# Maxima added to the queries on VectorE, from one bank, and selector copies moved to the second stage

### What is the reference?

```python
attn = jnp.einsum('bhnd,bhmd->bhnm', q, k) * scale
attn = attn - diag_mask
attn = jax.nn.softmax(attn / temperature[0], axis=-1)
out = jnp.einsum('bhnm,bhmd->bhnd', attn, v)
```

```python
w_full = jnp.einsum('bsk,bske->bse', w, jax.nn.one_hot(top_idx, E, dtype=w.dtype))
y = y + y_e * w_full[..., e, None]
```

### What was edited?

The maxima are no longer added to the queries by TensorE. They are turned by `transpose` into one bank as bf16, and VectorE adds the turned maxima and the queries in one 128x1024 instruction that writes `q2_t`, in the unit's place `t` of the step. ScalarE's two copies of a unit are gone, and so are TensorE's two 128x512 matmuls that put the queries into the banks; the matmuls of zeros ahead of the turn rise by two. The selectors are copied in four instructions by ScalarE in the layer `sparse`, behind the squares of clip 1, and TensorE waits for them ahead of `ffn0`. VectorE takes the pieces of clip 1 (the turned tokens, the parts of queries and keys, the values) behind the third entry of a step's list instead of ahead of the first.

```diff
@@ -540,7 +540,6 @@
         LATER_STEP = {"tok": 5, "l1": 0}
 
         POWER_STEP = 9
-        SPREADS = [(0, 0, 4), (1, 0, 4), (1, 4, 8), (2, 0, 3), (2, 3, 6), (2, 6, 8), (3, 0, 4), (3, 4, 8), (3, 8, 12), (3, 12, 16)]
 
 
         STACKS = {
@@ -598,7 +597,9 @@
                 if st == "tok" and "p" in do and step >= POWER_STEP:
                     do["p"](step - POWER_STEP)
 
-                for name, *strip_no in ORDER[st][step % 4]:
+                for at, (name, *strip_no) in enumerate(ORDER[st][step % 4]):
+                    if at == 3 and "l" in do and 0 <= step - LATER_STEP[st] < len(LATER[st]):
+                        do["l"](lanes[1], LATER[st][step - LATER_STEP[st]])
 
                     k = step - LATE[name]
                     if name in do and 0 <= k < 4 * units:
@@ -675,6 +676,7 @@
                 if st == "ffn0":
                     pe.wait_ge(placed, PLACED)
                     pe.wait_ge(*set_v.at("late"))
+                    pe.wait_ge(*set_a.at("sel"))
                 for t in range(NT):
                     twice = L.ahead[:, src * NT + t, :, :] if st == "tok" else L.twice[:, t, :, :]
                     c = 512 * (t // 2) + P * (t % 2)
@@ -795,24 +797,19 @@
 
                 def turn_maxima(i):
 
-                    n, src, g = units[i]
-                    ps = [pair.take_one(pe, st, i, "t", m) for m in range(2)]
-                    keep_on(ps[0], BEFORE_MAXIMA.get((st, i), IN_UNIT[st]) - 2)
-                    if i == 0:
-                        pe.wait_ge(arranged[n][0], ARRANGED[st, 0] * 16 * 4)
-                    for m in range(2):
-                        pe.matmul(ps[m], identb[:, :], lanes[n].q[:, 2 * g + m, :], start=True, stop=False)
+                    ps = pair.take_one(pe, st, i, "t")
+                    keep_on(ps, BEFORE_MAXIMA.get((st, i), IN_UNIT[st]))
                     pe.wait_ge(*maxima_ready.at(st, i))
+                    ps = ps.bitcast(BF16)
                     for m in range(2):
                         for t in range(NT):
-                            mm = pe.matmul(ps[m][:, t * P:(t + 1) * P], mc_t[:, i % 2, t, m, :], identb[:, :], start=False, stop=t == NT - 1)
-                        mm.then_inc(*pair.fill(st, i, "t", m))
+                            mm = pe.transpose(ps[:, 512 * m + t * P:512 * m + (t + 1) * P], mc_t[:, i % 2, t, m, :], identb[:, :])
+                    mm.then_inc(*pair.fill(st, i, "t"))
 
                 def shifted(i, jt, h):
 
                     if jt == 0 and first(st, "e", 0, h):
-                        for m in range(2):
-                            pe.wait_ge(*pair.read(st, i, "t", m))
+                        pe.wait_ge(*pair.read(st, i, "t"))
                     ps = pair.take_one(pe, st, i, "e", jt, h)
                     pe.matmul(ps, key(i, h)[:, jt * P:(jt + 1) * P], query(i, h, True), start=True, stop=True)\
                         .then_inc(*pair.fill(st, i, "e", jt, h))
@@ -1354,17 +1351,14 @@
                     copy(power[:, :], ps[0:NST, P:P + NST])
                     finish(act, copy(power_t[:, :], ps[0:NST, 2 * P:2 * P + NST]), pair, "power", k)
                     act.nop().then_inc(*power_ready.inc(k + 1))
-                elif k - DOUBLINGS < len(SPREADS):
-                    which, a, b = SPREADS[k - DOUBLINGS]
-                    if which == 0:
-                        i = copy(sel0[:, :, :].rearrange("p a (j d) -> p (a j) d", j=2), sel8s[:, 0:4].unsqueeze(2).broadcast_to([P, 4, 64]))
-                    elif which == 3:
-                        i = copy(sel3[:, a:b, :], sel16s[:, a:b].unsqueeze(2).broadcast_to([P, b - a, P]))
-                    else:
-                        i = copy((sel1 if which == 1 else sel2)[:, a:b, :],
-                                 sel8s[:, a:b].unsqueeze(2).broadcast_to([P, b - a, P if which == 1 else HID]))
-                    if k - DOUBLINGS + 1 == len(SPREADS):
-                        i.then_inc(*set_a.inc("sel"))
+
+            def spread_selectors():
+
+
+                copy(sel0[:, :, :].rearrange("p a (j d) -> p (a j) d", j=2), sel8s[:, 0:4].unsqueeze(2).broadcast_to([P, 4, 64]))
+                copy(sel1[:, :, :], sel8s[:, :].unsqueeze(2).broadcast_to([P, 8, P]))
+                copy(sel2[:, :, :], sel8s[:, :].unsqueeze(2).broadcast_to([P, 8, HID]))
+                copy(sel3[:, :, :], sel16s[:, :].unsqueeze(2).broadcast_to([P, 16, P])).then_inc(*set_a.inc("sel"))
 
             def layernorm_sums(L):
 
@@ -1440,9 +1434,6 @@
                 def shift(i):
 
 
-                    for m in range(2):
-                        act.wait_ge(*pair.filled(st, i, "t", m))
-                        copy(q2_t[:, i % 2, m, :], pair.view_one(st, i, "t", m)).then_inc(*pair.free(st, i, "t", m))
                     if st == "l1":
                         n, _, g = units[i]
                         S, mine = lanes[n].small, slice(4 * g, 4 * g + 4)
@@ -1587,6 +1578,7 @@
                         i = act.activation(L.hid[:, 7, t * P:(t + 1) * P], L.hid[:, 6, t * P:(t + 1) * P], ACT.Square,
                                            accum_out=L.stat[:, 0, t:t + 1])
                     i.then_inc(*act_rsp.inc(st, n, "square"))
+                    spread_selectors()
                 yield
                 act.wait_ge(*act_req.at(st, n, "soft"))
                 for t in range(NT):
@@ -2066,7 +2058,6 @@
 
 
                 dve.wait_ge(placed, PLACED)
-                dve.wait_ge(*set_a.at("sel"))
                 dve.wait_ge(*set_p.at("cleared"))
                 dve.wait_ge(doubled, DOUBLES)
                 start(dve.tensor_tensor(l3_bqs[:, :], l3_b[:, 0:1], l3_qscale[:, :], ALU.mult))
@@ -2199,6 +2190,17 @@
                         step(dve.tensor_tensor(left, neg, parts[0], ALU.subtract))
                         finish(dve, dve.tensor_tensor(parts[2], left, parts[1], ALU.subtract), maxima_ready, st, i)
 
+                def shift(i):
+
+                    n, src, g = units[i]
+                    dve.wait_ge(*pair.filled(st, i, "t"))
+                    if i == 0:
+                        dve.wait_ge(arranged[n][0], ARRANGED[st, 0] * 16 * 4)
+                    if i >= 2:
+                        dve.wait_ge(*pair.filled(st, i - 2, "e", 3, last(st, "e", 3)))
+                    ps = pair.view_one(st, i, "t").bitcast(BF16).rearrange("p (m c) -> p m c", m=2)
+                    finish(dve, dve.tensor_tensor(q2_t[:, i % 2, :, :], ps, lanes[n].q[:, 2 * g:2 * g + 2, :], ALU.add), pair, st, i, "t")
+
                 def own_part(i):
 
 
@@ -2264,7 +2266,7 @@
                     elif j == 5:
                         next(begun[0])
 
-                run_schedule(st, dict(h=lambda L, what: later(st, L, what), m=maxima,
+                run_schedule(st, dict(l=lambda L, what: later(st, L, what), m=maxima, t=shift,
                                       c=own_part, s=normalise, n=next_stage))
                 attended(lanes[1])
                 advanced(begun[1], to - 1)
```

### What does the profiler show before the change?

One profiled execution on the slowest core, in us unless ns is written; L12 is line 12 of the kernel. 1 busy time (PEld: TensorE's weight loads), 2 busy tenths in 40 slices (PEclk: granted clock), 3 DMA queues, 4 the chain that ended last, 5 costly groups with the idle time before them and its releaser, 6 DMA issues.

```text
span 590.2 us, 8577 instructions; the slowest of 8 cores (582.6 to 590.2 us)
## 1 busy us (share of the span) xinstructions
PE 508.2 (86%) x2999; PEld 216.3 (37%) x2999; DVE 400.6 (68%) x1132; ACT 294.0 (50%) x678; POOL 72.4 (12%) x78
## 2 busy tenths in 40 slices
PE   8999999996979987898998779786778899787993
PEld 4533323232534541353222323333555422354321
DVE  7787899875569573469995457545555887657466
ACT  2798789885141414233778280611652442443640
POOL 6133000000160410060000001120001000100001
PEclk9879999998899997896999999978879799996998
DMA  8634767400000000044000000000000000000000
GB/s 217 177 99 113 205 77 95 109 1 2 0 1 1 1 1 1 0 108 107 1 2 1 1 1 0 2 0 2 1 0 2 1 1 1 1 0 2 0 1 18
DMA packets 21685, 19.96 MB, mean 34 GB/s; under 512 B 8811, under 2 KB 20843, under 8 KB 21259
## 3 DMA queue, kind: packets, MB, share of 16 engines
q1 hardware_dynamic: 21643, 19.42, 14.4%
HBM read 12.90 MB, written 6.51 MB: 33 GB/s over the span
## 4 chain that ended last, share of the span: by engine, by line
PE 45%; DVE 18%; ACT 8%; issue 3%; POOL 2%; DVEq 0%; POOLq 0%; ACTq 0%
PE pair L509 9%; DVE neg_t L2181 4%; PE pair L642 4%; PE pair L523 3%; PE heads_bank L1168 2%; PE heads_bank L1290 2%; PE pair L1078 2%; ACT prob_t L1514 2%; PE heads_bank L1172 2%; ACT arena L1718 2%; PE heads_bank L1195 2%; PE pair L1033 1%; PE heads_bank L829 1%; PE pair L681 1%; ACT arena L1325 1%
## 5 line engine op out<-in xcount | busy, mean ns | idle before, releaser
L2181 DVE TENSOR_REDUCE neg_t<-pair 128x1 f32<-128x512 f32 x167 | 106.5, 685 | 11.9 <-PE pair L793 8.8
L1438 ACT ACTIVATE prob_t<-pair 128x512 f32<-128x512 f32 x160 | 87.7, 610 | 12.9 <-PE pair L817 11.3
L1794 POOL TENSOR_TENSOR stat<-stat,minus_half 128x4 f32<-128x4 f32 (+1 forms) x24 | 27.1, 1130 | 450.1 <-DVE stat L2097 377.0
L642 PE MATMUL pair<-zeros_t 128*128 128x512 bf16 x264 | 66.1, 399 | 3.2 <-DVE neg_t L2181 2.5
L509 PE MATMUL pair<-xt,w_parts 64*128 64x512 f32 (+2 forms) x204 | 57.9, 686 | 7.9 <-ACT arena L1658 3.9
L2353 DVE TENSOR_TENSOR arena<-arena,pair 128x1024 f32<-128x1024 f32 (+1 forms) x38 | 44.5, 1190 | 25.8 <-PE pair L1078 24.7
L829 PE MATMUL heads_bank<-prob_t,arena 128*9 128x512 f32 x384 | 50.2, 595 | 4.0 <-ACT prob_t L1438 4.0
L817 PE MATMUL pair<-q_t,arena 64*128 64x512 bf16 x160 | 50.6, 383 | 2.9 <-ACT q_t L1325 0.6
L793 PE MATMUL pair<-arena 64*128 64x512 bf16 x140 | 43.5, 388 | 2.7 <-ACT prob_t L1438 2.0
L1325 ACT ACTIVATE xt<-pair 128x256 f32<-128x256 f32 x18 | 6.9, 385 | 71.4 <-PE pair L681 71.4
L642 PEld LDWEIGHTS pair<-zeros_t 128*128 128x128 bf16 x264 | 25.0, 101 | 34.9 <-issue 9.6
(11 more groups left out here) (414 smaller groups left out, 925.6 us busy)
## 6 DMA issues: line engine op xcount, KB each, us to landing
arena<-spread_rows SPq DMA_DIRECT2D x20, 192.0 KB, 3.6
skew<-kern SPq DMA_DIRECT2D x1, 2264.0 KB, 25.2
w_parts<-in_split SPq DMA_DIRECT2D x2, 1024.0 KB, 8.2
whole<-in_whole SPq DMA_DIRECT2D x1, 1866.5 KB, 10.4
spread_rows<-ahead SPq DMA_DIRECT2D x14, 128.0 KB, 2.6
scan_t<-skew SPq DMA_DIRECT2D x1, 1224.0 KB, 7.0
spread_rows<-ahead SPq DMA_DIRECT2D x6, 192.0 KB, 3.1
w_parts<-in_split SPq DMA_DIRECT2D x1, 960.0 KB, 10.4
```

The costliest lines, as they stand in the source:

```text
L642: pe.matmul(bank[:, 0:512], zeros_t[:, 0:P], zeros_t[:, :], start=True, stop=True)
L1438: act.activation(pb, pair.view_one(st, i, "e", jt, h), ACT.Exp).then_inc(*pair.free(st, i, "e", jt, h))
L1794: finish(pool, pool.tensor_tensor(L.stat[:, 3, a:b], L.stat[:, 2, a:b], minus_half[:, a:b], ALU.pow), rstd_ready, st, L.n, tag)
L2181: dve.tensor_reduce(neg_t[:, b, it, h:h + 1], ps, AX.X, ALU.max, negate=True).then_inc(*pair.free(st, i, "m", it, h))
```

### How long did it take before?

| | before |
|---|---|
| median of 3 runs (lowest to highest) | 589.08 us (588.56 to 592.24) |
| the profiled execution | 592.36 us, span of its slowest core 590.2 us |
| TensorE matmul busy | 508.2 us (86%), 2999 instructions |
| VectorE busy | 400.6 us (68%) |
| ScalarE busy | 294.0 us (50%) |
| GpSimd busy | 72.4 us (12%) |
| mean granted TensorE clock of the slowest core | 0.927 |
| row maxima (VectorE, 128x512 each) | 167, 106.5 us busy |
| exponentials (ScalarE, 128x512 each) | 160 and 32, 87.7 and 19.5 us busy |

### Did it help?

Change in run time: +0.54%.

The kernel after takes 592.87 us against 589.24 us, medians of 20 runs each; the ratio is 1.0054, 95% interval 1.0042 to 1.0066, so it is slower by about 3.2 us.

A forecast was written before the change was run, and what follows sets the result against it. No engine alone set the pace before; VectorE would after. Middle units +2.4 us, second attention +1.5, about 2 given back, selector copies nothing: about +2 us, so 591 us, between 583 and 599 us.

The forecast's parts named there:

- what gives back 2 us in all: Whole kernel: relief of ScalarE, one bank fewer a unit and later pieces of clip 1 give back about 2 us.
- The addition: VectorE, per bank: one 128x1024 addition, priced from the f32 row of 1219 ns, adds 1.22 us.
- the middle units of the first attention: First attention, six of eight units: VectorE sets the pace, each unit about 0.4 us longer, +2.4 us in all.
- The second attention: Second attention: VectorE goes from 47.86 us of 55 to 52.74, put at +1.5 us.
- The selector copies: ScalarE: the copies meet 8.98 us of idle time and cost nothing.
- The forecast's strongest case for a gain: Middle units: ScalarE's copies set pace, addition much shorter; nine units shrink about 0.8 us each, 582 us; over 1% faster: 0.2.

### Why was the prediction right in its total and wrong in its steps?

The forecast was about 2 us slower; measured were 3.2 us (ratio 1.0054, 592.87 us), inside the range. That the total came so near is luck: its terms were off in both directions and offset one another.

The main cause of the slowdown is one VectorE piece, the three instructions on clip 1's own scores in the second attention, which the change moved from the head of a step to behind a row maximum. With this one piece back at the head, and all else of the change kept, the kernel took 587.36 us, ratio 0.9954 to the kernel before instead of 1.0054. So, by the difference of the ratios, the piece costs about 1%, some 6 us, and the rest of the change saves about 0.5%. The forecast counted the later pieces among what gives back 2 us in all, a term for which it had no row; that is the step that failed. The pieces that VectorE takes later are, by its function `later`, the values of clip 1 and these own scores; the turned tokens and the parts of queries and keys, which the account of the change lists, are not among them. With the later pieces alone added to the kernel before, the ratio was 1.0139. They cost 0.9 us in the first attention and 2.1 to 2.3 us in the second, on the cores whose TensorE is at half clock when the own scores come: VectorE then waits 1.86 us idle for a strip of scores and does the piece behind it, where before it did the piece in the wait.

The rest is the clock, which the forecast did not have at all. On the slowest core of the kernel after, TensorE waits while VectorE catches up, busy 1.16 of 3.40 us right behind a half-clock stretch, and then the clock is at half for another 6.8 us; with the piece at the head of its step it is busy 2.14 us and the clock stays full there. Over the cores of all profiles on which such a stretch begins 12.3 to 12.7 us into the second attention, the late piece goes with 17.0 or 20.5 us at half clock there, the piece at the head with 10.2 or 13.7 us. The Trainium skill's page "TensorE: Matmul & The Clock Gate", section "HAM oscillation — how this bites in real kernels", tells of waits, there for DMA, that throw TensorE back to half clock again and again; the trace agrees in so far as the clock falls behind a stretch of waits for VectorE, the longest of the matmuls 1.3 us.

Afterwards some cores take a long way from the sixth layer to the end: that layer takes 27.4 us at a granted clock of 0.81 on the slowest core, where the same core before took 24.9 us at 0.93, and all of it 220.9 us instead of 215.4. The kernel before knows this way too, 27.4 us and 220.8 us on the slowest core of its own profile, but seldom takes it: 4 of 112 core executions span 589 us or more, against 68 of 152 after. With the piece back at the head none of 64 does. So the piece is shown to make the long way common; by which path from the second attention to the sixth layer is not shown, as two other cores after have the same two half-clock stretches in the second attention and end at 584.8 and 585.0 us. Matmuls of zeros that kept the sixth layer at full clock left a half-clock stretch in the seventh and did not make the two kernels equal: 590.21 us after and 588.55 us before, one run of each.

The addition was put at 1.22 us, the row of an f32 addition of the same width. It took 0.68 us. That term was mis-sized, and its sign in the sum with it: the middle units of the first attention were to grow by about 0.4 us and shrank, from 12.62 to 12.64 us to 12.34, 12.45 and 12.02 us, maxima to maxima. VectorE did become the engine that fills the unit, 12.03 of 12.30 us, and the unit shrank all the same. That it shrank because ScalarE, down from 11.55 to 8.98 us of a unit, is waited for less is likely and was not isolated.

The second attention was given 1.5 us more, for VectorE's load. It took 2.1 us more, but not for that: with the addition in it and the own scores first it took 60.9 us, as before.

The selector copies were put at nothing, since ScalarE had 8.98 us of idle time where they went. That held: 4.70 us of it are left.

The forecast's strongest case for a gain, to 582 us, was a much shorter addition and units that shrink. Its mechanism is real and came in part: with VectorE's pieces of clip 1 back at the head of their steps the first attention takes 90.2 us, 1.9 us less than before.

### What carries over to other kernels?

Before a piece of an engine that works in order is moved to a later place in a step, look for the wait that it fills where it is: here 1.3 us of work lay in a wait of nearly 2 us, and behind it the same work went with some 6 us more. Where several engines pass work round, take the price of an instruction from a row of the same type, and compare before and after stage by stage on several cores, since a core can lose several microseconds of clock in later stages that the change never touched. And count over many runs how often a core takes such a slow way: the one profile of either kernel shows it here, though the kernel before takes it seldom.

### What did the runs show of the hardware that was not expected?

A bf16 addition with one operand in PSUM takes 683 ns for 1024 columns, an f32 one 1219 ns. The same late piece costs 2.1 us or more on a core whose TensorE has been at half clock since 12.4 us into the stage (63.0 us, and 60.9 us with the piece at the head), and 0.2 us where it falls to half clock only at 18.8 us (60.4 us, and 60.2 us with the piece at the head). And cores that run the same instructions end up to 6.7 us apart, 584.8 to 591.5 us, with mean granted clocks of 0.937 and 0.918.
